# First weight chunks in halves, and another order of the first gate product, in a cross-attention kernel

## The edit

The first chunk of both weights (`wqT`, `wkT`) is transferred in two halves of 256 columns and cast in two halves, and the first four products of g become eight, each over one half of the columns. Seven products of zeros stand ahead of them instead of ten. In the vg product of the first key tile, all products with the high part of `wg2` come first and the four with its low part last; before, each chunk's three products stood together.

```diff
@@ sync
-            for c in range(C):
+            for j in range(2):
+                sync.dma_start(wqT_raw[:, 0, half(j)], io["wqT"][:, 0, half(j)]).then_inc(wq0_in[j], 16)
+            for c in range(1, C):
                 sync.dma_start(wqT_raw[:, c], io["wqT"][:, c]).then_inc(qk_in[c], 16)
@@ tensor
-            for _ in range(10):
+            for _ in range(7):
                 pe.matmul(turn_ps[:, :], zeros[:, 0:P], zeros[:, :], start=True, stop=True)
+            for j in range(2):
+
+                if j == 0:
+                    pe.wait_ge(wq0_hi, 1)
+                else:
+                    pe.wait_ge(qk_hi, 1)
+                for cc in range(C):
+                    if j == 0 and cc % 2 == 0:
+                        pe.wait_ge(wk0_hi, cc // 2 + 1)
+                    pe.matmul(bank[bank_of(J["g", cc])][:, half(j)], wkT[:, HI, 0, cc * P:(cc + 1) * P], wqT[:, HI, 0, half(j)],
+                              start=j == 0, stop=False)
             for c in range(C):
 
                 for n, (s, m) in enumerate(PRODUCTS):
+                    if c == 0 and n == 0:
+                        continue
                     if n == 0:
                         pe.wait_ge(qk_hi, 2 * c + 1)
-                        if c == 0:
-                            pe.wait_ge(wk0_hi, 1)
@@ tensor, first gate product
-                for c in range(C):
-                    if k == 1:
+                if k == 1:
+                    for c in range(C):
+                        pe.wait_ge(wg2_hi, c + 1)
+                        pe.matmul(ps[:, :], vT[0][:, HI, c, :], wg2[:, HI, c, :], start=c == 0, stop=False)
+                        pe.matmul(ps[:, :], vT[0][:, LO, c, :], wg2[:, HI, c, :], start=False, stop=False)
+                    for c in range(C):
                         pe.wait_ge(wg2_lo[c % 2], c // 2 + 1)
-                    last = products(ps[:, :], lambda s, c: vT[(k - 1) % 2][:, s, c, :], lambda s, c: wg2[:, s, c, :], (c,))
+                        last = pe.matmul(ps[:, :], vT[0][:, HI, c, :], wg2[:, LO, c, :], start=False, stop=c == C - 1)
+                else:
+                    last = products(ps[:, :], lambda s, c: vT[(k - 1) % 2][:, s, c, :], lambda s, c: wg2[:, s, c, :])
@@ scalar
-            for c in range(C):
+            for j in range(2):
+                act.dma_start(wkT_raw[:, 0, half(j)], io["wkT"][:, 0, half(j)]).then_inc(wk0_in[j], 16)
+            for c in range(1, C):
                 act.dma_start(wkT_raw[:, c], io["wkT"][:, c]).then_inc(qk_in[c], 16)
-            for c in range(C):
+            for j in range(2):
+                act.wait_ge(wq0_in[j], 16)
+                hi(wqT[:, HI, 0, half(j)], wqT_raw[:, 0, half(j)], (wq0_hi, qk_hi)[j])
+            for c in range(1, C):
@@ vector
-            dve.wait_ge(qk_in[0], 32)
-            dve.tensor_copy(wkT[:, HI, 0], wkT_raw[:, 0]).then_inc(wk0_hi, 1)
+            for j in range(2):
+                dve.wait_ge(wk0_in[j], 16)
+                dve.tensor_copy(wkT[:, HI, 0, half(j)], wkT_raw[:, 0, half(j)]).then_inc(wk0_hi, 1)
```

More of the change, by code:

```diff
@@ L158, in build @@
         rinv = sb("rinv", H0 + 2912, [P, T])
+        wq0_in, wk0_in = ([sem(f"{w}0_in{j}") for j in range(2)] for w in ("wq", "wk"))
         qk_in = [sem(f"qk_in{c}") for c in range(C)]
@@ L174, in build @@
         ident_zeroed, ident_made, half_made = sem("ident_zeroed"), sem("ident_made"), sem("half_made")
-        wk0_hi = sem("wk0_hi")
+        wq0_hi, wk0_hi = sem("wq0_hi"), sem("wk0_hi")
         qk_hi, qk_lo, wg1_hi, wg1_lo = sem("qk_hi"), sem("qk_lo"), sem("wg1_hi"), sem("wg1_lo")
@@ L206, in f32, with half @@
             return ap.bitcast(F32)
+        def half(j):
+            return slice(j * D // 2, (j + 1) * D // 2)
         def row(ap):
@@ L375, in _ @@
                         last = pe.matmul(bank[bank_of(J["g", cc])][:, :], wkT[:, s, c, cc * P:(cc + 1) * P], wqT[:, m, c, :],
-                                         start=(c == 0 and n == 0), stop=(c == C - 1 and n == 2))
+                                         start=False, stop=(c == C - 1 and n == 2))
                         if c == C - 1 and n == 2:
@@ L504, in xT_hi_of @@
                     act.activation(xT[b % 2][:, HI, c], x_raw[:, c], ACT.Copy).then_inc(xT_hi, 1)
-            for c in range(C):
+            for j in range(2):
+                act.dma_start(wkT_raw[:, 0, half(j)], io["wkT"][:, 0, half(j)]).then_inc(wk0_in[j], 16)
+            for c in range(1, C):
                 act.dma_start(wkT_raw[:, c], io["wkT"][:, c]).then_inc(qk_in[c], 16)
-            for c in range(C):
+            for j in range(2):
+                act.wait_ge(wq0_in[j], 16)
+                hi(wqT[:, HI, 0, half(j)], wqT_raw[:, 0, half(j)], (wq0_hi, qk_hi)[j])
+            for c in range(1, C):
                 act.wait_ge(qk_in[c], 32)
                 hi(wqT[:, HI, c], wqT_raw[:, c], qk_hi)
-                if c:
-                    hi(wkT[:, HI, c], wkT_raw[:, c], qk_hi)
+                hi(wkT[:, HI, c], wkT_raw[:, c], qk_hi)
             for c in range(C):
@@ L673, in _ @@
                 else:
-                    lo(wkT[:, LO, c], wkT_raw[:, c], wkT[:, HI, c], wk0_hi, 1, qk_lo)
+                    lo(wkT[:, LO, c], wkT_raw[:, c], wkT[:, HI, c], wk0_hi, 2, qk_lo)
             for c in range(C):
```

## What the kernel has to compute

```python
qp = q @ Wq + bq
kp = k @ Wk + bk
vp = v @ Wv + bv
w = softmax(einsum('bqd,bkd->bqk', qp, kp) * scale)
x = einsum('bqk,bkd->bqd', w, vp)
gate = concatenate((qp, x), axis=-1) @ Wg + bg
x = x * mask[..., None]
x = x * sigmoid(gate)
return x + q0
```

## Where the time went without the edit

| what | value |
|---|---|
| median of 3 runs | 401.82 us |
| the profiled execution | 401.24 us |
| its span, first to last instruction | 399.4 us |
| mean granted TensorE clock | 0.997 |
| TensorE busy | 391.9 us, 98% |
| VectorE / ScalarE / GpSimd busy | 269.0 / 229.2 / 134.5 us |
| TensorE's share of the chain that ended last | 94% |
| weight loads for the g products | x48, median 188 ns |
| weight loads for vg and for Wq Wg1 | x120 and x48, median 188 ns |

### Profiler output for the unedited kernel

One profiled execution on the slowest core, in us unless ns is written; L12 is line 12 of the kernel. 1 busy time (PEld: TensorE's weight loads), 2 busy tenths in 40 slices (PEclk: granted clock), 3 DMA queues, 4 the chain that ended last, 5 costly groups with the idle time before them and its releaser, 6 DMA issues.

```text
span 399.4 us, 7364 instructions
## 1 busy us (share of the span) xinstructions
PE 391.9 (98%) x2386; PEld 360.4 (90%) x2386; DVE 269.0 (67%) x648; ACT 229.2 (57%) x586; POOL 134.5 (34%) x115
## 2 busy tenths in 40 slices
PE   8999999999999999999999999999999999999993
PEld 5889987888899999999999999999999999999992
DVE  4787548664447767776776776776777677677676
ACT  4744233233337676676666666667666666666653
POOL 0004116544848333324333332432423333242100
PEclk9999999999999999999999999999999999999998
DMA  7995634457989988887979888797888879788122
GB/s 248 383 417 204 159 82 160 167 198 282 268 277 301 350 281 225 269 197 276 260 185 268 227 271 223 239 261 210 249 216 274 214 242 268 201 264 256 62 80 79
DMA packets 43440, 92.78 MB, mean 232 GB/s; under 512 B 5099, under 2 KB 5099, under 8 KB 42763
## 3 DMA queue, kind: packets, MB, share of 16 engines
q1 hardware_dynamic: 42539, 90.75, 74.8%
q10 hardware_dynamic: 864, 1.57, 1.1%
HBM read 65.03 MB, written 27.27 MB: 231 GB/s over the span
## 4 chain that ended last, share of the span: by engine, by line
PE 94%; ACT 1%; DVE 1%; DMA 1%; POOL 1%; issue 0%; DVEq 0%; ACTq 0%
PE psum L430 52%; PE psum L350 22%; PE psum L458 4%; PE psum L464 4%; PE psum L457 4%; PE psum L463 4%; PE psum L375 3%; PE psum L443 2%; PE psum L410 1%; DMA wkT_raw<-in_wkT 1%; POOL wg L833 1%; ACT tanh_sb L608 0%; DVE gx L779 0%; DVE prod_sb L787 0%; ACT wg L495 0%
## 5 line engine op out<-in xcount | busy, mean ns | idle before, releaser
L430 PE MATMUL psum<-ws,xT 128*128 128x296 f32 x1536 | 227.9, 303 | 0.0
L430 PEld LDWEIGHTS psum<-ws,xT 128*128 128x128 f32 x1536 | 219.1, 189 | 5.5
L833 POOL TENSOR_TENSOR xT<-x_raw,xT 128x512 fp32r<-128x512 f32 x64 | 82.6, 1294 | 148.1 <-ACT xT L616 148.1
L779 DVE SCALAR_TENSOR_TENSOR gx<-psum,rinv,gx 128x512 f32<-128x512 f32 x64 | 48.1, 752 | 50.4 <-PE psum L458 50.3
L608 ACT ACTIVATE tanh_sb<-gx 128x512 f32<-128x512 f32 x64 | 40.5, 633 | 53.2 <-DVE gx L779 53.2
L787 DVE SCALAR_TENSOR_TENSOR prod_sb<-tanh_sb,psum 128x512 f32<-128x512 f32 x64 | 44.0, 687 | 24.8 <-ACT tanh_sb L608 24.8
L576 ACT ACTIVATE gx<-psum 128x512 f32<-128x512 f32 x64 | 38.3, 599 | 37.8 <-DVE sc L755 37.8
L801 DVE SCALAR_TENSOR_TENSOR out_sb<-prod_sb,out_factor,x_rows 128x512 f32<-128x512 f32 x64 | 48.8, 763 | 0.3 <-issue 0.3
L616 ACT ACTIVATE xT<-x_raw 128x512 fp32r<-128x512 f32 x60 | 37.2, 621 | 1.4 <-DMA x_raw<-in_xT 1.4
L350 PE MATMUL psum<-wv,ctxT 128*128 128x512 f32 x120 | 30.0, 399 | 0.0
L350 PE MATMUL psum<-wg,vT 128*128 128x512 f32 x120 | 29.6, 393 | 0.1
(11 more groups left out here) (78 smaller groups left out, 422.9 us busy)
## 6 DMA issues: line engine op xcount, KB each, us to landing
x_rows<-in_x SPq DMA_DIRECT2D x32, 512.0 KB, 6.3
out_y<-out_sb SPq DMA_DIRECT2D x64, 256.0 KB, 3.0
x_raw<-in_xT SPq DMA_DIRECT2D x62, 256.0 KB, 5.5
v_dram<-v_st SPq DMA_DIRECT2D x20, 512.0 KB, 3.8
v_ext<-v_dram SPq DMA_DIRECT2D x32, 320.0 KB, 5.8
v_ext<-v_dram SPq DMA_DIRECT2D x16, 192.0 KB, 6.8
ctxT_raw<-in_ctxT SPq DMA_DIRECT2D x4, 640.0 KB, 10.4
ctx_rows<-in_ctx SPq DMA_DIRECT2D x4, 640.0 KB, 5.9
```

What stands on the lines that cost most here:

```text
L430: last = pe.matmul(ps[:, h, 0:HN], xT[b % 2][:, s, c, q], ws[b % 2][:, m, c, h, :], start=(c == 0 and (s, m) == PRODUCTS[0]), stop=(c == C ...
L779: dve.scalar_tensor_tensor(gx[:, n % 3, :], vgate_ps[n % 2][:, :], rinv[:, n % T:n % T + 1], gx[:, n % 3, :], ALU.mult, ALU.add).then_inc( ...
L833: pool.tensor_tensor(dst, src, f32(hi_), ALU.subtract).then_inc(made, 1)
```

## Measured

Change in run time: +0.43%.

The changed kernel takes 403.62 us (median of 12 runs, 402.64 to 404.80); the kernel before takes 401.94 us (median of 12, 400.99 to 403.14). The ratio is 1.0043 with a 95% interval of 1.0031 to 1.0056: slower by 1.7 us.

The account below looks back on a forecast made before the run. The prediction took TensorE to bound the kernel at both places; 401.8 us less 0.1 at the start and 0.4 at the gate product gave 401.3 us, range 400.3 to 402.6.

Parts of the forecast that it names:

- TensorE bounds both places: Start and first gate product: TensorE is busy 98% of the span and holds 94% of the chain of waits.
- The first product begins at 4.95 us: Start: a fifth ScalarE issue ends the table load near 4.55 us; the first g product begins 0.3 us earlier than 5.25.
- Eight half products cost up to 1.1 us against 0.92 for four whole ones: Start, first products of g: halving them takes back 0.2 us, leaving net 0.1 us saved.
- The later chunks stay ahead of TensorE.: Start: weight chunks after the first were claimed to stay ahead of TensorE; no size of its own, net start saving 0.1 us.
- The new order leaves one product instead of three behind GpSimd: 0.4 us: Gate product: two products fewer behind GpSimd's subtractions, 0.22 us each, save 0.4 us; GpSimd ends no earlier.
- Whatever ends earlier there should reach the end almost one to one.: Start and gate: time saved at either place should shorten the whole run almost equally, 0.1 and 0.4 us.
- The clock, named as the strongest way to the other side, near 404 us: Start: seven zero products leave TensorE idle 0.7 us; faster level 3 us later, about 14 products cost double; no separate chance.

## Review

### Why the prediction was wrong

The forecast was 401.3 us, 0.5 under the kernel before; the kernel takes 403.62, 1.7 over it. There are two causes, one in each part of the change, and the larger is in the start: with the first weight chunks transferred in halves, both second chunks have landed only at 8.20 us instead of 6.3, TensorE waits 1.36 us for them, and the g products end 1.41 us later. With the first chunks transferred whole again and all else of the start kept, they had landed by 6.25 us, nothing waited, and the stage ended at 16.35 us, 0.1 before that of the kernel before. The second cause is 0.7 us at the gate product. Both losses are shown at their place in the traces. That undoing them brings the time back is not shown for the start: with the first chunks whole the kernel still took 403.13 us, as with them halved (403.11, beside 401.75 for the kernel before).

- **TensorE bounds both places.** True: it is busy for 97% of the span and holds 94% of the chain.
- **The first product begins at 4.95 us, because ScalarE's fifth issue puts the table load back.** Right: the load ended at 4.39 us and the product began at 4.88.
- **Eight half products cost up to 1.1 us against 0.92 for four whole ones.** Right: 1.05 us (4.88 to 5.93).
- **"The later chunks stay ahead of TensorE."** This step failed, and it turned 0.1 us of gain into 1.4 of loss. It had no row under it: the forecast moved the first chunk and held the others still. In the kernel before the second chunks had landed by 6.3 us, TensorE was done with the first ones near 8.0 (twelve products at 0.23 us from 5.25), and 1.2 us of casts lay between: about half a microsecond of slack. The halving took 1.9 us. The queue that carries wkT (q10) shows it in what it moved in the first 6 us, before and then after (packets, MB, share of 16 engines):

```profile
q10 hardware_dynamic: 317, 0.58, 26.2%
```

```profile
q10 hardware_dynamic: 402, 0.48, 28.1%
```

  More packets, a larger share of the engines' time, fewer bytes. One fifth transfer on each queue, with 2 KB pieces (first chunks in 112 and 16 rows), put the second chunks at 7.50 us, so 1.2 of the 1.9 us came there without 1 KB pieces. What makes the rest isn't known. The Trainium skill, "DMA: Bandwidth & Descriptors", section "Queues, rings and completion order", says that one copy is spread over up to 16 engines, each of which takes turns between the queues, and section "Why a DMA increments its semaphore by 16 and not by 1" that it counts as landed only when all of them are through. The trace agrees. It records each engine's increment, 32 for the two second chunks together: half of them had come by 6.01 us (5.70 in the kernel before), but the last eight came between 6.59 and 8.20 us (5.92 and 6.29 in the kernel before), and the very last alone, 0.7 us behind the one ahead of it. So the first half was 0.3 us late, and single engines' shares made the rest. In the same way 28 had come by 6.5 us with the split into 112 and 16 rows, and the last four between 7.19 and 7.50. Why these shares lagged isn't known.
- **The new order leaves one product instead of three behind GpSimd: 0.4 us.** Right in itself: 0.44 us from the first weight load to the transposes behind. GpSimd did end no earlier.
- **"Whatever ends earlier there should reach the end almost one to one."** This failed at the gate product. Its result reaches VectorE 0.47 us earlier, counted from its first weight load, while GpSimd's subtraction for v keeps its time. VectorE's first reduction over the context now meets that subtraction (0.93 us instead of 0.68), the second begins 0.25 us after GpSimd's next one instead of with it and takes 1.58 instead of 0.69, and vT's low part behind them comes so late that TensorE waits 1.33 us instead of 0.20. Net: 0.69 us lost. With the two reductions left out the new order gained 0.47 us up to the second gate product, where 0.4 was forecast of it, and 0.60 by the medians (401.11 beside 401.71), whose intervals overlap.
- **The clock, named as the strongest way to the other side, near 404 us.** The time came near it for another reason. In the profiled execution of the kernel after, the half products started 0.12 us apart and the whole ones 0.23, so nothing was lost to the clock there. With the changed start and the old gate order TensorE did work at half rate until 8.8 us (2.08 us for the half products instead of 1.22), and the stage ended at 17.90 us, 0.02 from where it ended without that: it reached the second chunks at 9.56 us, by when they were ready, where at full rate it had to wait until 9.42. That the two came out alike is chance. Seven products of zeros alone took 401.70 us beside 401.83. The price was mis-sized too: in 3 us at half rate some seven products pass where fourteen would, which loses 1.5 us, and 401.3 would become 402.8 and not 404.

The parts don't add up by their medians: 1.36 us for the start and 0.95 for the gate product, 1.68 together. The ratios say the same, 0.49% and 0.32% beside 0.43%, and only the low ends of their intervals (0.33% and 0.17%) add up to something inside that of the whole (0.31% to 0.56%). A part of it is TensorE's slow beginning in single executions: that of the new gate order lost 0.84 us so, in a start that it doesn't change. A third wait blurs all the small differences: early in the loop a chunk of x reaches ScalarE more or less late. It cost TensorE 1.6 us more in the execution with whole first chunks than in the kernel before, whose start was by then 0.1 us behind. So for the start the marks in the traces carry the verdict, and the medians don't. Whether another timing of the start makes that wait, or the slow beginning, more frequent wasn't tried; if it does, a part of the start's loss would stay with whole first chunks too, as 403.13 us suggests.

### What to carry to other kernels

Before splitting a first transfer, note when the transfers behind it land and how much slack their user has: half the first chunk came earlier, and the second came 1.9 us later. An engine that gets its work earlier can run into a neighbour that it just missed before; look at what else both do in the next microseconds, and test a gain of half a microsecond with the neighbour's work left out, since moving it may only move the collision. A part that gives back its gain in a trace but not in the medians may have another wait that varies; look for that one before judging. And two traces that reach a mark at the same time needn't have come there the same way: look at what held the engine in each.

### What the runs showed of the hardware

- A VectorE reduction with both inputs in SBUF stood still here while a GpSimd subtraction that reads SBUF was under way. Alone it takes 0.68 us. When GpSimd was under way it ended 0.54 to 0.56 us after GpSimd did, three times: GpSimd's end at 66.25, 67.99 and (before the change) 67.59, the reduction's at 66.80, 68.53 and 68.15. And GpSimd's subtraction took 1.84 us instead of 1.29 when the reduction began at the same time and went first. VectorE's additions with one input in PSUM kept 0.69 us. The Trainium skill, "SBUF — State Buffer", section "Who interferes with whom", says that a VectorE instruction with two SBUF inputs contends with a GpSimd instruction that reads SBUF, and that the order of issue decides who is blocked. These traces agree: a difference of 0.25 us in who came first was worth 0.9 us.
- The rate of TensorE in the start differed between executions of the same instructions. Ten products of zeros took 3.97 us in one trace and 4.45 in another, and the g products behind them ended at 16.47 and 17.31 us. The granted clock reads 1.00 throughout in both, and for the first microseconds that isn't a reading: the traces' record of the clock begins only at 4.55 and 7.13 us, and at 8.81 with the changed start alone, which is where the spacing of the products falls from 0.43 to 0.23 us.
- After longer idle times the granted clock did fall in the records. With the first chunks in halves by rows TensorE was idle for 3.18 us before its first product at 7.53, and with the reductions moved it waited 2.37 us up to 75.0 us. The stretches of those two kernels (TensorE busy, PEld, DVE, ACT and POOL busy, clock, DMA share, GB/s):

```profile
8.00:9.00 1.00, 1.00 (x8) 1.00 (x7) 1.00 (x2) 0.68 (x2) 0.00 (x0) 0.71 1.07 399
9.00:10.00 1.00, 1.00 (x3) 0.72 (x3) 1.00 (x3) 1.00 (x3) 0.00 (x0) 0.50 1.03 352
```

```profile
75.00:76.00 1.00, 0.97 (x4) 0.86 (x5) 1.00 (x3) 0.00 (x0) 0.00 (x0) 1.00 1.06 416
76.00:77.00 1.00, 1.00 (x5) 0.79 (x4) 0.70 (x3) 0.63 (x1) 0.16 (x1) 0.77 0.23 88
77.00:78.00 1.00, 1.00 (x4) 0.80 (x3) 0.00 (x0) 0.00 (x0) 1.00 (x1) 0.50 0.00 0
```

  0.50 is the lower level, 1.2 GHz. In the second kernel the clock was full for the first microsecond of work and fell near 76.5 us (0.77 over 76 to 77), 1.5 us after work had resumed. Over 8 to 12 us in the first and 76 to 80 in the second the granted clock falls short of full speed by 1.7 us in sum, so a wait can cost more than its length. In the kernel after, TensorE's wait of 1.36 us before the second chunks had no such price: the clock reads 1.00 behind it.
- ScalarE's table load (1.28 us) ran ahead of the data where a single wait stood before the first cast (in the kernel before it began at 2.78 us, and the cast behind it still had to wait for data until 4.57). Where two waits stood there it began only when both were met, at 5.76 us, and lay on the path in full. That was one kernel.
